# Normalised rows of both chunks turned by transposing DMA loads

### Which function is being tuned?

```python
x = layernorm(x + attention(x, Wqkv) @ Wproj.T + bproj)   # float32, softmax over 4096 keys
gate_up = x @ dequant(gate_up_packed, gate_up_scales).T   # 2 x 5632 columns
h = silu(gate_up[..., :5632]) * gate_up[..., 5632:]
y = h @ dequant(down_packed, down_scales).T
x = layernorm(x + y / sqrt(mean(y * y) + 1e-6))
```

### What was edited?

The 256 transposes on TensorE, the identity matrix and ScalarE's copies of the turned tiles are gone. ScalarE's cast to float16 now also reorders the columns of a row, and ScalarE stores all 16 tiles of rows to HBM as they are. SyncE loads them back with transposing DMA loads: the eight of chunk 0 during the output projection, one behind each row tile from the second on, and the eight of chunk 1 at the place of the plain loads before. VectorE makes the sums of x for chunk 0 beside the row tiles from the eleventh on (from the eighth on before), after a wait for all eight loads. The first gate-up products wait for the end of the exponentials and of the attention's last read of PSUM instead of for the copies of the turned tiles. Left out below are the lists of semaphores, the tensor h1f_scr (16 tiles of 128 x 2048 float16) in place of h1t_scr (8 tiles), and views that fell away.

```diff
@@ -761,27 +759,6 @@
                 if hc == HC - 1:
                     mm.then_inc(S.oc_done, 1)
                 yield 2
-        if tile >= 1:
-            pe_turn(t, S, M, tile - 1, exact)
-
-
-def pe_turn(t, S, M, tile, exact):
-
-    if tile == 0:
-        t.wait_ge(S.ident_done, 1)
-        t.wait_ge(S.exp_done, SLOTS * STEPS)
-    if tile >= 2:
-        t.wait_ge(S.h1t_evac, tile if tile == TILES - 1 else tile - 1)
-    if tile == TILES - 2:
-        t.wait_ge(S.ctx_evac, SLOTS * QBLOCKS)
-        if not exact:
-            t.wait_ge(S.flag_done, 1)
-    t.wait_ge(S.h1b_done, tile + 1)
-    rows = M.h1b[tile % 2][:].rearrange("t (u p j) -> t u j p", u=4, j=4)
-    out = M.pC16 if tile >= TILES - 2 else M.pH[tile % 2]
-    for k in range(HC):
-        mm = t.transpose(out[:, k, :], rows[:, k // 4, k % 4, :], M.ident[:])
-    mm.then_inc(S.turned, 1)
 
 
 def pe_product(t, M, out, w, x, start, stop):
@@ -813,9 +790,11 @@
     elif ch >= 1:
         t.wait_ge(S.y_copied, copied(ch - 1, "m4", op, 3))
     elif op == 0:
-        t.wait_ge(S.h1t_evac, TILES - 2)
+        t.wait_ge(S.exp_done, SLOTS * STEPS)
     else:
-        t.wait_ge(S.h1t_evac, TILES)
+        t.wait_ge(S.ctx_evac, SLOTS * QBLOCKS)
+        if not exact:
+            t.wait_ge(S.flag_done, 1)
         t.wait_ge(S.oc_evac, 4 * TILES)
     pe_product(t, M, b, summed(2), M.x_part(ch, 1, 1), True, True).then_inc(S.product_done, 1)
     if op >= 2:
@@ -829,8 +808,6 @@
     pe_product(t, M, b, part(0, 0), M.x_part(ch, 0, 1), False, True).then_inc(S.product_done, 1)
     t.wait_ge(S.t_step, t_steps(g, "sum"))
     pe_product(t, M, a, part(1, 1), M.x_part(ch, 1, 0), False, True).then_inc(S.product_done, 1)
-    if g == 0:
-        pe_turn(t, S, M, TILES - 1, exact)
     t.wait_ge(S.m1_copied, g + 1)
     pe_product(t, M, c, part(0, 1), M.SX[ch][2], False, True).then_inc(S.product_done, 1)
     if op >= 2:
@@ -994,20 +971,13 @@
     if tile == 0:
         for j in range(TURNED_RING):
             a.wait_ge(S.ctx_stored[j], ctx_stores(SLOTS * QBLOCKS - 1, j))
-    if tile >= X_TILES + 2:
-        a.wait_ge(S.h1t_stored[tile % 2], 16 * ((tile - X_TILES) // 2))
-    a.copy(out=M.h1b[tile % 2][:], in_=M.T[tile % OUT_RING][:]).then_inc(S.h1b_done, 1)
-
-
-def act_h1t_evac(a, S, M, tile):
-
-    a.wait_ge(S.turned, tile + 1)
-    turned = M.pC16 if tile >= TILES - 2 else M.pH[tile % 2]
-    out = M.X[0][:, tile] if tile < X_TILES else M.h1b[tile % 2][:].rearrange("p (k t) -> p k t", k=HC)
-    a.copy(out=out, in_=turned).then_inc(S.h1t_evac, 1)
-    if tile >= X_TILES:
-        a.wait_ge(S.h1t_evac, tile + 1)
-        a.dma_start(out=M.d_h1t[tile - X_TILES], in_=out).then_inc(S.h1t_stored[tile % 2], 16)
+    if tile >= 2:
+        a.wait_ge(S.h1f_stored[tile % 2], 16 * (tile // 2))
+    a.copy(out=M.h1b[tile % 2][:].rearrange("t (u j p) -> t u j p", u=4, j=4),
+           in_=M.T[tile % OUT_RING][:].rearrange("t (u p j) -> t u j p", u=4, j=4)
+           ).then_inc(S.h1b_done, 1)
+    a.wait_ge(S.h1b_done, tile + 1)
+    a.dma_start(out=M.d_h1f[tile], in_=M.h1b[tile % 2][:]).then_inc(S.h1f_stored[tile % 2], 16)
 
 
 def act_gate_copies(a, S, M, g):
@@ -1082,13 +1052,9 @@
             g += 1
     for tile in range(TILES - 1):
         act_h1_cast(a, S, M, tile)
-        if tile >= 1:
-            act_h1t_evac(a, S, M, tile - 1)
-    act_h1t_evac(a, S, M, TILES - 2)
     act_gate_copies(a, S, M, 0)
     act_h1_cast(a, S, M, TILES - 1)
     act_silu_hi(a, S, M, 0)
-    act_h1t_evac(a, S, M, TILES - 1)
     act_silu_lo(a, S, M, 0)
 
     for ch in range(FCH):
@@ -1363,12 +1329,11 @@
                 v.wait_ge(S.wt_stored[j], weights_stored(DEQ_UNITS - 2 + j))
     else:
         v.wait_ge(S.down_done, product_end(ch - 1, "m7"))
-        v.wait_ge(S.h1t_in[0], 16 * X_TILES)
+        v.wait_ge(S.h1t_in[ch], 16 * X_TILES)
     pieces = [slice(p, p + 1) for p in range(4)] if ch == 0 else [slice(0, 4)]
     for s in pieces:
-        for tt in range(s.start, s.stop):
-            if ch == 0:
-                v.wait_ge(S.h1t_evac, 4 + tt + 1)
+        if ch == 0:
+            v.wait_ge(S.h1t_in[ch], 16 * X_TILES)
         x11, x12, x21, x22 = (M.x_part(ch, half, block)[:, s] for half in range(2) for block in range(2))
         s1, s2, s3 = (M.SX[ch][k][:, s] for k in range(3))
         v.tensor_tensor(out=s1, in0=x11, in1=x22, op=ALU.add)
@@ -1795,7 +1760,7 @@
             v.wait_ge(S.ok_sum, 1)
             v.tensor_scalar(out=M.flag[:], in0=M.bank(4)[:, 0:1], scalar1=127.5, scalar2=None,
                             op0=ALU.is_lt).then_inc(S.flag_done, 1)
-        if q > 4 * (X_TILES - 1):
+        if q > 4 * (X_TILES + 2):
             for _ in range((2, 2, 1, 0)[(q - 1) % 4]):
                 if next(x_sums, first) is first:
                     next(first, None)
@@ -1934,8 +1899,6 @@
             g.dma_start(out=M.wq[0][:], in_=M.d_wqkv[1, 0]).then_inc(S.wk_in, 16)
             g.dma_start(out=M.wq[1][:], in_=M.d_wqkv[1, 1]).then_inc(S.wv_in, 16)
 
-    g.affine_select(out=M.ident[:], in_=M.ones[:], pattern=[[-1, 128]], compare_op=ALU.is_equal,
-                    fill=0.0, base=0, channel_multiplier=1).then_inc(S.ident_done, 1)
     g.wait_ge(S.pv_done, (SLOTS - 1) * STEPS)
     g.dma_start(out=M.bias[:], in_=M.d_bias.to_broadcast([128, H])).then_inc(S.bias_in, 16)
     g.wait_ge(S.proj_done, slot_end(SLOTS - 1))
@@ -2045,10 +2008,12 @@
                 in_=M.d_xrows[tile * 128:(tile + 1) * 128, :]).then_inc(S.xr_in[tile % OUT_RING], 16)
 
 
-def sp_h1t_load(y, S, M, tt):
-    y.wait_ge(S.h1t_stored[tt % 2], 16 * (X_TILES // 2))
-    y.wait_ge(S.down_done, product_end(0, "m1"))
-    y.dma_start(out=M.X[1][:, tt], in_=M.d_h1t[tt]).then_inc(S.h1t_in[0], 16)
+def sp_h1t_load(y, S, M, ch, tt):
+    tile = X_TILES * ch + tt
+    y.wait_ge(S.h1f_stored[tile % 2], 16 * (tile // 2 + 1 if ch == 0 else TILES // 2))
+    if ch:
+        y.wait_ge(S.down_done, product_end(0, "m1"))
+    y.dma_start_transpose(out=M.X[ch][:, tt], in_=M.d_h1f[tile]).then_inc(S.h1t_in[ch], 16)
 
 
 def sp_wraw_load(y, S, M, g):
@@ -2135,6 +2100,8 @@
         if 1 <= tile and xr < TILES:
             sp_xr_load(y, S, M, xr)
             xr += 1
+        if 1 <= tile <= X_TILES:
+            sp_h1t_load(y, S, M, 0, tile - 1)
     for j in range(2):
         y.wait_ge(S.h1_stored[j], 16 * (TILES // OUT_RING))
     y.wait_ge(S.h1b_done, TILES - 2)
@@ -2153,7 +2120,7 @@
                 if ch == 0:
                     y.wait_ge(S.h1_stored[2], 16 * (TILES // OUT_RING))
                     for j in range(2):
-                        y.wait_ge(S.h1t_stored[j], 16 * (X_TILES // 2))
+                        y.wait_ge(S.h1f_stored[j], 16 * (TILES // 2))
                 for n in range(3):
                     sp_wd_load(y, S, M, ch, n)
         y.wait_ge(S.product_done, products(g, "m6"))
@@ -2162,7 +2129,7 @@
                 y.wait_ge(S.t_stored[0], 32 * T_UNITS)
             sp_wd_load(y, S, M, ch, n)
             if ch == 0 and 54 <= n < 54 + X_TILES:
-                sp_h1t_load(y, S, M, n - 54)
+                sp_h1t_load(y, S, M, 1, n - 54)
             if ch == 0 and n == 67:
                 y.wait_ge(S.down_done, product_end(0, "m6"))
                 sp_wraw_load(y, S, M, GU_OPS)
```

More of the change, by code:

```diff
@@ L322 @@
     max_scores max_read max_step nm_done nrow_out nrow_in ok_part ok_done ok_sum flag_done
-    xrb_done oc_done oc_evac b_stat b_var b_eps b_rstd h1_done h1b_done ident_done turned h1t_evac ctx_turned
+    xrb_done oc_done oc_evac b_stat b_var b_eps b_rstd h1_done h1b_done ctx_turned
     product_done
@@ L329 @@
 """.split()
-SEVERAL = {"ctx_stored": TURNED_RING, "pk_in": CODE_RING, "wt_stored": 2, "ctxt_in": CTXT_RING, "xr_in": OUT_RING, "h1_stored": OUT_RING, "h1t_stored": 2, "h1t_in": 1, "wraw_in": 2, "t_in": 1, "t_stored": 1, "wd_in": WD_RING, "out_last": 2, "wdx_in": 1}
+SEVERAL = {"ctx_stored": TURNED_RING, "pk_in": CODE_RING, "wt_stored": 2, "ctxt_in": CTXT_RING, "xr_in": OUT_RING, "h1_stored": OUT_RING, "h1f_stored": 2, "h1t_in": FCH, "wraw_in": 2, "t_in": 1, "t_stored": 1, "wd_in": WD_RING, "out_last": 2, "wdx_in": 1}
 POOL_ONE = "bias_in wk_in wv_in wq_in".split()
@@ L376, in __init__ @@
         self.d_h1 = dram("h1_scr", [TOK, H], F32)
-        self.d_h1t = dram("h1t_scr", [X_TILES, 128, HC, 128], F16)
+        self.d_h1f = dram("h1f_scr", [TILES, 128, H], F16)
         def at(offset, name, shape, dt):
@@ L385, in __init__ @@
         self.rstdB = [at(c0 + 480 + 32 * j, f"rstdB{j}", [128, 1], F32) for j in range(2)]
-        self.ident = at(c0, "ident", [128, 128], F16)
         self.statY = [at(c0 + 544 + 96 * j, f"statY{j}", [128, 4, 6], F32) for j in range(4)]
@@ L496, in __init__ @@
         self.pC = psum("pC", 1024)
-        self.pC16 = self.pC[:].bitcast(F16)[:, 0:2048].rearrange("p (k t) -> p k t", k=HC)
         self.pJ = [psum(f"pJ{j}", 512) for j in range(2)]
```

### Where does the old version spend its time?

The page is one execution under the profiler, slowest core; times in us unless marked ns, Lnnn a source line. Parts: engine busy times, 40 slices in busy tenths (PEclk is TensorE's granted clock), DMA queues, the critical chain, the costliest instruction groups (busy, mean ns, idle before and its releaser), DMA issues.

```text
span 3799.5 us, 82731 instructions; the slowest of 8 cores (3792.7 to 3799.5 us)
## 1 busy us (share of the span) xinstructions
PE 3726.2 (98%) x30982; PEld 2431.4 (64%) x31393; DVE 2419.2 (64%) x4358; ACT 1434.4 (38%) x1738; POOL 222.0 (6%) x421
## 2 busy tenths in 40 slices
PE   7999999999999999999999999999999999999998
PEld 5888888887888888888754444444444444444443
DVE  3466666666776666767336778876604687666328
ACT  0255655556555555566862222112110111221001
POOL 1100000000000000000000000000001010000002
PEclk9999999999999999999999999999999999999999
DMA  9868767686776767777755567732357433222576
GB/s 137 133 125 149 135 137 153 125 159 127 160 148 132 150 130 137 156 143 157 143 127 172 193 213 259 261 122 106 105 164 233 147 129 133 89 89 95 152 212 213
DMA packets 380571, 574.86 MB, mean 151 GB/s; under 512 B 186000, under 2 KB 264848, under 8 KB 360592
## 3 DMA queue, kind: packets, MB, share of 16 engines
q1 hardware_dynamic: 330496, 364.45, 31.5%
q0 software_dynamic: 46080, 183.52, 28.3%
q10 hardware_dynamic: 3600, 21.50, 1.4%
HBM read 584.06 MB, written 138.41 MB: 190 GB/s over the span
## 4 chain that ended last, share of the span: by engine, by line
PE 92%; DVE 2%; ACT 2%; DMA 2%; issue 2%; POOL 0%; DVEq 0%; ACTq 0%; POOLq 0%; SPq 0%
PE pJ L642 14%; PE pS L790 14%; PE pC L735 11%; PE pS L716 10%; PE pJ L652 10%; PE pC L790 8%; PE pS L878 6%; PE pJ L790 6%; PE pJ L758 6%; PE pC L878 3%; PE pJ L878 3%; ACT P L985 2%; DMA x<-xc 1%; PE pS L783 0%; DMA wraw_scr<-bits 0%
## 5 line engine op out<-in xcount | busy, mean ns | idle before, releaser
L985 ACT ACTIVATE P<-pS 128x1024 bf16<-128x1024 f32 x1024 | 1036.9, 1026 | 485.1 <-PE pS L716 474.8
L735 PE MATMUL pC<-V,P 128*128 128x129 bf16 x8192 | 633.1, 220 | 2.1 <-DVE ctxg L1264 1.7
L716 PE MATMUL pS<-Q,K 128*128 128x512 bf16 x1711 | 536.4, 379 | 19.9 <-ACT P L985 1.6
L735 PEld LDWEIGHTS pC<-V,P 128*128 128x128 bf16 x8192 | 534.0, 98 | 34.1 <-issue 5.0
L642 PE MATMUL pJ<-x,wq 128*128 128x256 bf16 x2256 | 326.6, 273 | 5.9 <-DMA x<-xc 2.7
L642 PEld LDWEIGHTS pJ<-x,wq 128*128 128x128 bf16 x2256 | 212.8, 98 | 80.5 <-issue 8.2
L1045 ACT ACTIVATE slo<-tu 128x512 bf16<-128x512 f32 x88 | 55.4, 630 | 477.4 <-DVE tu L1455 477.4
L1833 POOL DMA_DIRECT2D x<-xc x260 | 138.6, 535 | 1654.2 <-PE pJ L652 1596.3
L652 PEld LDWEIGHTS pJ<-wq,x 128*128 128x128 bf16 x3024 | 196.4, 98 | 45.5
L642 PE MATMUL pJ<-xs,ws 128*128 128x256 bf16 x1504 | 222.1, 273 | 3.4 <-DVE xs L1149 1.7
L652 PE MATMUL pJ<-wq,x 128*128 128x128 bf16 x3024 | 224.0, 219 | 0.1
(11 more groups left out here) (213 smaller groups left out, 5508.9 us busy)
## 6 DMA issues: line engine op xcount, KB each, us to landing
x<-xc POOLq DMA_DIRECT2D x264, 512.0 KB, 7.3
wraw<-wraw_scr SPq DMA_DIRECT2D x88, 1024.0 KB, 4.8
wraw_scr<-bits SPq DMA_DIRECT2D x88, 512.0 KB, 5.3
wd<-wdt_scr SPq DMA_DIRECT2D x75, 512.0 KB, 5.0
wd<-wdn_scr SPq DMA_DIRECT2D x60, 512.0 KB, 4.2
wdn_scr<-bits SPq DMA_DIRECT2D x44, 512.0 KB, 5.3
wt<-wdn_scr SPq DMA_DIRECT2D x44, 512.0 KB, 7.4
wdt_scr<-wt SPq DMA_DIRECT2D x44, 512.0 KB, 8.9
```

The costliest lines, as they stand in the source:

```text
L716: mm = t.matmul(M.pS[n % 2][:, h * 512:(h + 1) * 512], M.K[s % 2][:, l, kt * 128:(kt + 1) * 128], M.Q[s % 2][:, l, qc * 512:(qc + 1) * 512 ...
L735: mm = t.matmul(M.pC[:, o:o + 129], M.P[n % 3][:, h * 512 + qt * 128:h * 512 + (qt + 1) * 128], M.V[s % 2][:, 2 * p + h, l, :], start=(p = ...
L985: a.activation(out=M.P[n % 3][:], in_=M.pS[n % 2][:], func=AF.Exp, bias=0.0, scale=NORM).then_inc(S.exp_done, 1)
```

### How long did it take before?

| | before |
|---|---|
| time, median of 3 runs | 3802.87 us (3799.86 to 3934.19) |
| the profiled execution's own time | 3801.07 us |
| its span, slowest core (all: 3792.7 to 3799.5) | 3799.5 us |
| TensorE matmuls, busy | 3726.2 us, 98% |
| VectorE, busy | 2419.2 us, 64% |
| ScalarE, busy | 1434.4 us, 38% |
| GpSimd, busy | 222.0 us, 6% |
| share of the chain that ended last: PE, DVE, ACT, DMA, issue | 92%, 2%, 2%, 2%, 2% |
| granted TensorE clock | 0.9 or more of full speed in each of the 40 slices |
| core's HBM and SBUF traffic by DMA | 574.86 MB, mean 151 GB/s |

### What did the forecast say?

The prediction took TensorE to set the pace where the change acts. From 3803 us it took 14 us of transposes and added 3 us for late adds or gate-up's start, giving 3792 us, range 3782 to 3870 us.

### What happened to the run time?

Change in run time: +0.26%.

| | before | after |
|---|---|---|
| time, median of 12 runs | 3802.84 us | 3815.85 us |
| ratio, with its 95% interval | | 1.0026 [1.0018, 1.0034] |
| slowest core of the profiled execution | 3799.5 us | 3812.8 us |
| fastest core of it | 3792.7 us | 3788.3 us |
| mean of its eight cores | 3796.1 us | 3796.8 us |

What follows compares the result with a forecast made beforehand.

Steps and rivals of the forecast that it cites:

- The gain: Output projection: taking each row tile's 16 transposes off TensorE saves 0.90 us a tile, 14 us over 16 tiles.
- the 3 us that the forecast allowed: Upper end of 1 to 3 us allowed for a late VectorE add or for the start of gate-up.
- the loads of chunk 0: Output projection: these transposing loads have two row tiles, near 28 us, before their first reader.
- the ScalarE copies that went: ScalarE's copies of the turned tiles go with the transposes; they lie off the path that sets the end.
- the delay of SyncE's queue: Chunk 1 loads, between pieces of down weights: holding the queue up to 5 us each loses 12 us, hidden by buffers.
- five pieces of weights that lie ahead: Down weights waiting in the buffers, worth 18 us, cover the queue's 12 us loss, so nothing is lost.
- The 5 us to issue a load: Chunk 1 loads, between pieces of down weights: a transposing load holds the queue for up to 5 us.
- The rival of 20 us a load: Chunk 1 loads hold the queue 20 us each: weights 114 us late, about 3903 us; stalls that size one in five.

### Why was the prediction wrong?

**The gain: right.** It was put at 0.90 us a tile, 14 us in all. A core without stalls was 13.4 us faster in the output projection, and another 0.9 us of transposes left gate-up. With plain loads in place of the transposing ones and the cast in order, the mean core gained 13.3 us.

**Forecast 3792 us, a little faster; measured 3815.85 us, slower by 0.26% [0.18%, 0.34%].** The main cause is the transposing loads. With the same 16 loads of the same bytes at the same places made plain, and nothing else changed, the kernel took 3792.52 us, 0.9974 [0.9962, 0.9986] of the time before, and the output projection 221.0 to 221.1 us on every core, where with the change it took from 221.1 to 240.1. That this is almost the forecast's number is in part luck: the 3 us that the forecast allowed stood for late sums and the start of gate-up, and what filled their place was mainly the slower cast, of which it said nothing.

**The step that failed: the loads of chunk 0 were priced by their deadline alone.** The prediction said they have two row tiles, near 28 us, before their first reader, and allowed 1 to 3 us for late sums and the start of gate-up. It did not ask what two more transfers in each row tile, one of them turning, do to the others, and it put nothing for the time that SyncE needs to issue a transposing load ahead of the x rows. DMA share in the stretch from 1980 to 2100 us on the core that was last was 0.56 before, 0.82 with plain loads and 1.09 with transposing ones, and SyncE took 6.5 to 10.8 us to issue each of them there, against about 0.4 us for a plain one. On that core x rows came 10.2 us and the last turned tile 10.2 us late, and each stopped TensorE for almost 8 us. The x rows were late by their place in SyncE's queue: with their loads issued by ScalarE no core waited for them, though the share stayed at 0.98 to 1.09, and the kernel took 1.0015 [0.9989, 1.0041] of the time before. The deadline itself was too long as well: with plain loads, when nothing was late, the eighth load had 17.4 us from its issue to its first reader, not 28, and with the change VectorE came to it 6 us after its issue had begun, while it took 16.1 us to land. Stalls in this stage were 0 to 19.0 us by core, 7.0 on average.

**The cast was left out of the sum.** The diff gives it a strided read, and the prediction counted only the ScalarE copies that went. The cast went from 1.90 to 3.90 us, and through the silu and the weight sums behind it gate-up grew by 4.1 us on average, 5.0 counting the transposes that left it. Of these 3.7 are the cast's: with the cast alone read in order again gate-up fell from 536.9 to 533.2 us on average. But the kernel still took 3812.4 and 3814.2 us in two runs: the cast is not what made it slower than before.

**The down projection: the right question, but both terms were off.** The prediction set the delay of SyncE's queue, 8 x (5 - 3.5) = 12 us, against five pieces of weights that lie ahead, 18 us, and so put this stage at nothing. The 5 us to issue a load had no row behind them, yet 3.1 to 5.2 us on the core that was last came close. What was off is the rest. The piece between two such loads takes time of its own, so a pair took 5.2 us on average, and TensorE needs only 3.2 us a piece, as one in six is half a piece: 8 x (5.2 - 3.2) = 16 us. And what lies ahead is worth 15.3 us, of which the landing of the load takes 6.2, which the sum left out: 9 us, not 18. That leaves 7 us; the stage grew by 7.4 us on that core and by 3.3 on average. With plain loads it took 265.7 to 266.6 us, as before. The rival of 20 us a load, 3903 us in all, did not come: the longest issue on any core was 6.2 us here and 11.8 us in the output projection.

**The slowest of eight counts.** Average losses of 7.0 us in the output projection, 4.1 in gate-up and 3.3 in the down projection against 13.4 gained leave the mean core at +1.0 us by this sum, +0.7 measured. The forecast treated the stall as one number; it differs from core to core and from run to run (in one run core 2, in another core 7 was last), and the largest of eight made +13 us of it.

The Trainium skill, page "Advanced Engine Details and Errata", section "X-Bar Transpose (TRN2)", says: "TRN2 transpose DMAs are as fast as regular DMAs". Measured alone here, a transposing load took 3.4 us against 2.1 for a plain one of the same 512 KB, so the trace does not agree for rows of this shape. The Trainium skill, page "DMA: Bandwidth & Descriptors", section "Latency and other measured facts", gives 261 GB/s for transposing DMAs with a non-contiguous middle dimension, measured on one kernel. Eight loads behind one another moved 157 GB/s here, below that.

### What carries over to other kernels?

Work moved from a full engine to DMA is paid in the share of the DMA engines in that very stage: add up what is there, price the new transfers from a run that has only them, and see whether the sum comes near 1. Here, at 1.04 to 1.13, the other transfers of the stage landed later too, and whether that cost anything hung on the slack of each. Count that slack from the issue of a load, as its queue lets it go, and take the landing off it. A load's time of issue matters beside its landing where one queue serves deadlines in order. On eight cores with a maximum as metric, a change that trades a sure cost for a wait that varies must win by the worst core, so look at the spread of a stage over the cores before the mean.

### What did the runs show of the hardware?

- One transposing load of 128 x 2048 float16 made 2080 packets, a plain one 144. The packet totals of the DMA view, for the stretches of eight loads with nothing beside them, first transposing and then plain:

```profile
DMA packets 16641, 4.20 MB, mean 157 GB/s; under 512 B 16640, under 2 KB 16640, under 8 KB 16640
```

```profile
DMA packets 1152, 4.19 MB, mean 255 GB/s; under 512 B 128, under 2 KB 128, under 8 KB 1152
```

Alone a transposing load kept SyncE 2.0 to 4.1 us at issuing (core 2), among the traffic of the output projection 6.1 to 11.8 us over all cores; a plain load 0.36 us where the queue was free. The time of its packets was 2.9 us of all 16 engines alone (a plain load 1.7); in the output projection a transposing load added 4 us to the share over a plain one.
- ScalarE's cast of 128 x 2048 from float32 to float16 took 1.90 us read in order and 3.90 us with elements four apart.
- A wait of TensorE can cost more than its length. On core 2 after 3.15 us without work its clock was granted at 0.50, the level of 1.2 GHz, in the stretch from 2205 to 2210 us, and the next 16 matmuls took 6.55 us, not 3.62. It does not follow from the wait alone: on core 0 of the same execution, after the same 3.15 us, the clock stayed at 1.00 and they took 3.61. After 1.15 us, in the kernel with plain loads and the cast in order, they took 3.61. Busy time by stretch, core 2 with the change (us; matmuls, weight loads, VectorE, ScalarE, GpSimd; granted clock, DMA share, GB/s):

```profile
2200.00:2205.00 5.00, 2.21 (x11) 0.78 (x8) 2.60 (x5) 1.88 (x2) 0.62 (x1) 0.95 0.82 265
2205.00:2210.00 5.00, 4.63 (x11) 1.61 (x12) 4.28 (x7) 1.22 (x2) 0.00 (x0) 0.50 1.00 412
2210.00:2215.00 5.00, 5.00 (x22) 2.14 (x21) 1.21 (x2) 0.58 (x1) 0.00 (x0) 0.87 0.15 57
```
